# Feed-forward layer: running maximum over chunks made positive by ScalarE, output stored group by group, last group scaled on VectorE

**Trace summary.** The page is one execution under the profiler, slowest core; times in us unless marked ns, Lnnn a source line. Parts: engine busy times, 40 slices in busy tenths (PEclk is TensorE's granted clock), DMA queues, the critical chain, the costliest instruction groups (busy, mean ns, idle before and its releaser), DMA issues. The chain is left out here.

```text
span 2338.8 us, 57804 instructions
## 1 busy us (share of the span) xinstructions
PE 2115.2 (90%) x19590; PEld 1578.8 (68%) x19591; DVE 1472.2 (63%) x4145; ACT 1112.8 (48%) x2509; POOL 980.7 (42%) x1105
## 2 busy tenths in 40 slices
PE   6999999999989998999999999979969898777773
PEld 5888888888779986565566666647758787433331
DVE  5777777777656664784333333327867767777672
ACT  4666666666645442275122222216445555444542
POOL 4444444444300003344566666652123433145554
PEclk9999999999989988999899999989979999899996
DMA  4110010111000003040222222237710000000002
GB/s 137 33 31 30 30 30 30 30 30 30 30 8 10 11 10 111 1 198 18 77 87 85 88 87 85 87 124 279 240 42 11 7 9 7 3 0 1 0 0 72
DMA packets 120510, 128.80 MB, mean 55 GB/s; under 512 B 77537, under 2 KB 95074, under 8 KB 119138
## 3 DMA queue, kind: packets, MB, share of 16 engines
q1 hardware_dynamic: 104994, 87.12, 12.2%
q0 software_dynamic: 13824, 37.77, 5.1%
q10 hardware_dynamic: 1600, 2.72, 0.3%
HBM read 96.11 MB, written 27.26 MB: 53 GB/s over the span
## 5 line engine op out<-in xcount | busy, mean ns | idle before, releaser
L542 ACT ACTIVATE xa_prob<-xa_neg_s,xa_neg_max 128x256 f32<-128x256 f32 x512 | 224.5, 499 | 141.4 <-DVE xa_neg_max L420 141.4
L1904 PE MATMUL ex_ps_h<-moew_w,ex_xT 128*128 x576 | 274.9, 600 | 1.5 <-DVE ex_xT L1952 1.5
L1952 DVE COPY ex_xT<-ex_ps_x 128x256 f32<-128x256 f32 x144 | 61.1, 425 | 249.1 <-PE ex_ps_x L1911 249.1
L420 DVE CUSTOM_DVE_ANT_0 xa_neg_s<-xa_ps_s,xa_mask 128x256 f32<-128x256 f32 x512 | 191.4, 421 | 33.6 <-PE xa_ps_s L607 19.4
L1883 POOL DMA_INDIRECT ex_xg<-xn_rows,moe_in_row x144 | 139.6, 970 | 107.5 <-PE ex_ps_x L1911 98.6
L636 PEld LDWEIGHTS xa_ps_o<-xa_v,xa_probT 128*64 128x64 f32 x4096 | 141.2, 138 | 48.3 <-issue 43.0
L549 ACT ACTIVATE xa_probT<-xa_ps_s 128x512 f32<-128x512 f32 x256 | 152.0, 594 | 43.3 <-PE xa_ps_s L618 42.3
L636 PE MATMUL xa_ps_o<-xa_v,xa_probT 128*64 128x34 f32 x4096 | 170.2, 228 | 0.2 <-ACT xa_probT L549 0.2
L1937 ACT ACTIVATE ex_act_g<-ex_ps_h 128x256 f32<-128x256 f32 x144 | 55.2, 383 | 236.6 <-PE ex_ps_h L1904 236.6
L1888 POOL DMA_INDIRECT expert_outs<-moe_y,moe_out_row x144 | 142.1, 986 | 60.9 <-ACT moe_y L1941 59.1
L618 PE MATMUL xa_ps_s<-g_ident,xa_prob 128*128 128x128 f32 x1024 | 163.8, 283 | 2.7 <-ACT xa_prob L542 2.4
(11 more groups left out here) (319 smaller groups left out, 5090.1 us busy)
## 6 DMA issues: line engine op xcount, KB each, us to landing
xa_ctxT<-in_ctxT_dram SPq DMA_DIRECT2D x32, 512.0 KB, 3.6
xb_ctx_rows<-in_ctx_rows_dram SPq DMA_DIRECT2D x32, 512.0 KB, 3.7
xb_expert_y<-expert_outs SPq DMA_DIRECT2D x32, 512.0 KB, 4.4
moew_w<-in_moe_w_dram SPq DMA_DIRECT2D x8, 1024.0 KB, 11.8
xn_rows<-rs_xn SPq DMA_DIRECT2D x8, 512.0 KB, 2.9
moew_xw<-in_moe_w_dram SPq DMA_DIRECT2D x8, 512.0 KB, 19.7
out_dram<-g_x SPq DMA_DIRECT2D x1, 4096.0 KB, 13.5
g_x<-in_x_dram SPq DMA_DIRECT2D x2, 1536.0 KB, 15.3
```

The costliest lines, as they stand in the source:

```text
L420: ins = nc.vector.tensor_tensor_reduce(neg_s[:, u % 2, g, :], ps_s[j][:, g * S:(g + 1) * S], mask[:, b, :], -1.0, 3e38, ALU.add, ALU.min, ...
L542: ins = nc.scalar.activation(prob[:, u % 2, i, :], neg_s[:, u % 2, i, :], ACT.Exp, bias=neg_max[:, u % 2, i:i + 1], scale=-1.0)
L1904: mm = nc.tensor.matmul(ps_h[1 - par][:, :], xT[:, 1 - par, k, :], c.w1[:, own, k, :], start=(k == 0), stop=(k == KC - 1))
```

**Old kernel.**

| | us |
|---|---|
| median of 3 runs (lowest, highest) | 2348.63 (2345.78, 2349.60) |
| the profiled execution: its time, its span | 2340.59, 2338.8 |
| busy in the span: TensorE, VectorE, ScalarE, GpSimd | 2115.2, 1472.2, 1112.8, 980.7 |
| one group in the steady part of the feed-forward, from one joining of the maxima to the next (2121.9 to 2157.5) | 35.6 |
| busy in 2157 to 2193 (36 us): TensorE, VectorE, ScalarE, GpSimd | 26.71, 26.76, 16.97, 19.66 |
| the end: last joining of the maxima, last chunk scaled, last product done, end of the span | 2290.4, 2316.0, 2323.4, 2338.8 |

**Task.**

```python
def act_quant(x):
    scale = 127.0 / jnp.clip(jnp.max(jnp.abs(x), axis=-1, keepdims=True), 1e-05)
    return jnp.clip(jnp.round(x * scale), -128, 127) / scale
def bit_linear(x, w):            # w is rounded to -1, 0, 1 times its mean size
    xq = x + jax.lax.stop_gradient(act_quant(x) - x)
    wq = w + jax.lax.stop_gradient(weight_quant(w) - w)
    return jnp.einsum('bsd,hd->bsh', xq, wq)
...
h = bit_linear(x, w1)                       # 256 -> 1024
h = depthwise_conv1d(h.transpose(0, 2, 1), conv_w, conv_b)   # 3 taps
h = jax.nn.silu(h.transpose(0, 2, 1))
return bit_linear(h, w2)                    # 1024 -> 256
...
x = x + _L1_ffn_ref(_layernorm(x, axis=-1), ...)   # the output
```

**Patch.** The maximum over the chunks of a group is no longer reduced from four chunks at a time. After its silu, ScalarE writes the absolute value of each chunk to one of two buffers, and VectorE takes it into a running maximum: a copy for the first chunk, a two-operand maximum for the other seven. What follows on the maximum (transpose, top, scale, spread) stands one chunk later in the order of each engine. SyncE stores each group of four tiles when its last tile is updated, the last group in two halves, in place of one transfer of all 32 tiles at the end. For the last group, VectorE does the eight products by the scale and the eight additions that GpSimd did, ahead of its updates of the group before the last; GpSimd keeps those of the other seven groups.

```diff
@@ -2279,7 +2279,7 @@
             tile_steps(dve, step_and_following, lag=5, turn=4, peel=8)
 
 
-def feed_forward(nc, c, X, feed):
+def feed_forward(nc, c, X, feed, out):
 
 
 
@@ -2309,7 +2309,7 @@
         back_b = ph.sb("back_b", [P, 2, W])
         scale_b = ph.sb("scale_b", [P, 2, W])
         y = ph.sb("y", [P, 2, FC, W])
-        peak = ph.sb("peak", [P, 2, W])
+        peak, size = ph.sb("peak", [P, 2, W]), ph.sb("size", [P, 2, W])
         hq = ph.sb("hq", [P, 2, FC, W], BF16)
         ps_h = [ph.ps(f"h{i}") for i in range(2)]
         ps_y = [ph.ps(f"y{i}") for i in range(2)]
@@ -2321,11 +2321,12 @@
         back_done, back_ready = ph.sem("back_done"), ph.sem("back_ready")
         h_done, h_ready = ph.sem("h_done"), ph.sem("h_ready")
         taps_done, y_ready = ph.sem("taps_done"), ph.sem("y_ready")
+        size_ready = ph.sem("size_ready")
         silu_ready, peak_ready, peak_done = ph.sem("silu_ready"), ph.sem("peak_ready"), ph.sem("peak_done")
         top2_ready, scale2_ready = ph.sem("top2_ready"), ph.sem("scale2_ready")
         diag2_ready, scale_done, scale_ready = ph.sem("diag2_ready"), ph.sem("scale_done"), ph.sem("scale_ready")
         scaled, rounded, hq_ready = ph.sem("scaled"), ph.sem("rounded"), ph.sem("hq_ready")
-        o_done, x_updated = ph.sem("o_done"), ph.sem("x_updated")
+        o_done, x_updated, stored = ph.sem("o_done"), ph.sem("x_updated"), ph.sem("stored")
 
         def unit(s, f, ahead):
 
@@ -2333,6 +2334,15 @@
             g = s - 1 - (1 if f < ahead else 0)
             return g, (f - ahead) % FC
         block = ph.block()
+
+        @block.sync
+        def _(sp):
+            for g in range(n):
+                for half in range(1 if g < n - 1 else 2):
+                    tiles = slice(G * g, G * g + G) if g < n - 1 else slice(G * g + 2 * half, G * g + 2 * half + 2)
+                    sp.wait_ge(x_updated, tiles.stop)
+                    sp.dma_start(out.rearrange("t p e -> p t e")[:, tiles, :], X[:, tiles, :]).then_inc(stored, 16)
+            sp.wait_ge(stored, 16 * (n + 1))
 
         @block.gpsimd
         def _(pool):
@@ -2341,13 +2351,13 @@
                     if f == 2 and live(s, n) and later(s):
                         feed.inverse_std(pool, nc, s)
                     g, j = (s - 2 if f >= 6 else s - 3), (f - 6) % FC
-                    if live(g, n):
+                    if live(g, n - 1):
                         gp = (par + (f < 6)) % 2
                         pool.wait_ge(scale_ready, g + 1)
                         nc.gpsimd.tensor_tensor(y[:, gp, j, :], y[:, gp, j, :], scale_b[:, gp, :], ALU.mult)\
                             .then_inc(scaled, 1)
                     g, j = (s - 2 if f >= 7 else s - 3), (f - 7) % FC
-                    if live(g, n):
+                    if live(g, n - 1):
                         gp = (par + (f < 7)) % 2
 
 
@@ -2390,17 +2400,6 @@
                                                h[:, j % 4, :, 1:T + 1], cw[:, j, 1:2],
                                                ps_y[j % 2][:, :].rearrange("p (b t) -> p b t", t=T),
                                                ALU.mult, ALU.add).then_inc(y_ready, 1)
-                    g, half = (s - 1, 0) if f == 7 else (q, 1)
-                    if f in (3, 7) and live(g, n):
-
-                        dve.wait_ge(silu_ready, FC * g + 4 * half + 4)
-                        wait(dve, peak_done, g)
-                        V.tensor_reduce(peak[:, half, :],
-                                        y[:, (par + 1 + half) % 2, 4 * half:4 * half + 4, :].rearrange("p j t -> p t j"),
-                                        AX.X, ALU.max, apply_absolute_value=True).then_inc(peak_ready, 1)
-                        if half:
-                            dve.wait_ge(peak_ready, 3 * g + 2)
-                            V.tensor_tensor(peak[:, 0, :], peak[:, 0, :], peak[:, 1, :], ALU.max).then_inc(peak_ready, 1)
                     if f == 0 and live(s, n) and later(s):
                         feed.statistics(dve, nc, s)
                     if f == 1 and live(s, n) and later(s):
@@ -2411,7 +2410,7 @@
                     if f == 4 and live(s, n) and later(s):
                         wait(dve, diag1_ready, s)
                         feed.scale(dve, nc, s)
-                    if f == 4 and live(q, n):
+                    if f == 5 and live(q, n):
                         dve.wait_ge(peak_done, q + 1)
                         wait(dve, diag2_ready, q)
                         V.tensor_reduce(top2[:, :], ps_x[:, :].rearrange("p (i c) -> p i c", i=G), AX.X, ALU.max)\
@@ -2424,12 +2423,40 @@
                         V.tensor_scalar(scale2[:, :], scale2[:, :], 127.0, None, ALU.mult)
                         V.tensor_scalar(back2[:, par, :], top2[:, :], w_mean[:, 1:2], 1.0 / 127, ALU.mult, ALU.mult)\
                             .then_inc(scale2_ready, 1)
+                    g, j = unit(s, f, 4)
+                    if live(g, n):
+                        yp = (par + 1 + (f < 4)) % 2
+                        dve.wait_ge(size_ready, FC * g + j + 1)
+                        if j == 0:
+                            wait(dve, peak_done, g - 1)
+                            ins = V.tensor_copy(peak[:, yp, :], size[:, j % 2, :])
+                        else:
+                            dve.wait_ge(peak_ready, FC * g + j)
+                            ins = V.tensor_tensor(peak[:, yp, :], size[:, j % 2, :], peak[:, yp, :], ALU.max)
+                        ins.then_inc(peak_ready, 1)
                     if f in (1, 2) and live(last, n):
                         for i in (2 * f - 2, 2 * f - 1):
                             dve.wait_ge(o_done, G * last + i + 1)
                             V.scalar_tensor_tensor(X[:, last * G + i, :], ps_o[i % 2][:, 0:E], back2[:, par, i:i + 1],
                                                    X[:, last * G + i, :], ALU.mult, ALU.add).then_inc(x_updated, 1)
-            tile_steps(dve, step, n=n, lag=4)
+
+            def last_scaled():
+                g, gp = n - 1, (n - 1) % 2
+                dve.wait_ge(scale_ready, n)
+                for j in range(FC + 1):
+                    if j < FC:
+                        V.tensor_tensor(y[:, gp, j, :], y[:, gp, j, :], scale_b[:, gp, :], ALU.mult).then_inc(scaled, 1)
+                    if j > 0:
+                        dve.wait_ge(scaled, FC * g + j)
+                        V.tensor_scalar(y[:, gp, j - 1, :], y[:, gp, j - 1, :], rounding[:, 0:1], None, ALU.add)\
+                            .then_inc(rounded, 1)
+
+            def step_or_last(s, par):
+                if isinstance(s, int) and s == n + 2:
+                    dve.wait_ge(rounded, FC * (n - 1))
+                    last_scaled()
+                step(s, par)
+            tile_steps(dve, step_or_last, n=n, lag=4)
 
         @block.scalar
         def _(act):
@@ -2450,6 +2477,12 @@
                         act.wait_ge(back_done, s + 1)
                         wait(act, h_ready, FC * (s - 1))
                         nc.scalar.activation(back_b[:, par, :], ps_b[:, :], ACT.Copy).then_inc(back_ready, 1)
+                    g, j = unit(s, f, 4)
+                    if live(g, n):
+                        act.wait_ge(silu_ready, FC * g + j + 1)
+                        wait(act, peak_ready, FC * g + j - 1)
+                        nc.scalar.activation(size[:, j % 2, :], y[:, (par + 1 + (f < 4)) % 2, j, :], ACT.Abs)\
+                            .then_inc(size_ready, 1)
                     g, j = unit(s, f, 3)
                     if live(g, n):
                         yj = y[:, (par + 1 + (f < 3)) % 2, j, :]
@@ -2462,12 +2495,6 @@
 
                         nc.scalar.activation(hq[:, gp, j, :], y[:, gp, j, :], ACT.Identity,
                                              bias=rounding[:, 1:2]).then_inc(hq_ready, 1)
-                    if f == 4 and live(q, n):
-                        act.wait_ge(scale2_ready, q + 1)
-                        wait(act, scale_done, q)
-                        for i in range(G):
-                            ins = nc.scalar.activation(diag2[:, i, :], c.ident[:, :], ACT.Copy, scale=scale2[:, i:i + 1])
-                        ins.then_inc(diag2_ready, 1)
                     if f == 5 and live(s, n):
                         act.wait_ge(scale1_ready, s + 1)
                         wait(act, xT_done, KC * s)
@@ -2479,6 +2506,12 @@
                         for i in range(G):
                             ins = nc.scalar.activation(diag1[:, i, :], c.ident[:, :], ACT.Copy, scale=back1[:, i:i + 1])
                         ins.then_inc(diag1_ready, 1)
+                    if f == 5 and live(q, n):
+                        act.wait_ge(scale2_ready, q + 1)
+                        wait(act, scale_done, q)
+                        for i in range(G):
+                            ins = nc.scalar.activation(diag2[:, i, :], c.ident[:, :], ACT.Copy, scale=scale2[:, i:i + 1])
+                        ins.then_inc(diag2_ready, 1)
```

(16 more changed lines are left out.)

**Effect.** New time over old: 0.9821, so faster.

The changed kernel takes 2306.16 us (median; 2303.88 to 2307.72) against 2348.05 us before: a ratio of 0.9821, 95% interval 0.9808 to 0.9834, so 42 us or 1.8% less. The forecast was 32 us less.

What follows compares the result with a forecast made beforehand. No engine was held to be full in the steady feed-forward; TensorE and VectorE hold each other up. Savings of 15 + 6 + 11 = 32 us from 2348.6 gave 2317 us, range 2290 to 2352.

Steps and rivals of the forecast that it cites:

- The bound of the steady part: Steady feed-forward: no engine is full; TensorE waits 4.4 us a group for the joined maximum, most of which goes.
- A gain of 2 us a group, 15 us in all: Steady feed-forward: without the long VectorE blocks and most of TensorE's wait, 2 us less a group, 15 us in all.
- The price of working beside GpSimd: VectorE's copy and maxima: about half fall into GpSimd's runs at 1 us more each, some 9.5 us a group.
- The strongest rival: Feed-forward: each maximum waits until GpSimd's run ends, losing about 40 us, time about 2372 us; slower was given 0.17.
- Nothing at the last maximum: End of the feed-forward: the last maximum still meets GpSimd's run, so no gain was counted there.
- The last scaling: Last group on VectorE: 9 us saved, 3 us given back because the group before the last waits for its updates.
- The store: End of the kernel: the 13.5 us store shrinks to one of 256 KB, estimated 2.5 us, saving 11 us.

**Why the direction and the range held, and the sum was 10 us short.**

The kernel became 42 us faster because three waits of the feed-forward got shorter, each shown by undoing it alone. With one transfer of the output at the end put back, the changed kernel takes 9.6 us more (11.0 us in the trace, from the start of the layer's work to the end); with the last group scaled on GpSimd again, 10.1 us more (9.1 us in the trace); with the two long reductions of a group and their old place in the order again, 21.1 us more (20.9 us in the trace). The three make 41.0 us in the traces, of 42.1 us between before and after. The largest, the new way to the maximum, is two causes: the transposes of the maximum stand one chunk later in TensorE's order (12.1 us), and the maximum is taken in short pieces (8.8 us on top of that).

**The bound of the steady part: right, but only half of the wait went.** The prediction said that no engine is full there, that TensorE stands 4.4 us a group for the joined maximum, and that most of this wait goes. A group took 35.6 us before and 33.6 us after, and TensorE's wait ahead of the transposes fell from 4.5 to 2.3 us in the loop.

**A gain of 2 us a group, 15 us in all: right in size, but its cause was named only in part.** Up to the transposes of the seventh group the gain is 16.4 us. The prediction gave it to the end of the long blocks and did not count the later place. With the reductions kept and only the transposes and what follows them moved one chunk later, a loop step already takes 33.6 to 34.3 us against 35.3 to 36.5 us with the reductions in the old place: the place in TensorE's order gives most of the gain in the loop (7.3 of 8.5 us in its four steps), since TensorE then does one more chunk of products while VectorE ends the maximum (its wait fell from 4.5 to 2.35 us by this alone). Of the 20.9 us of this part of the change, the later place gives 12.1 us and the short pieces 8.8 us, most of them at the two ends of the layer. The other order, short pieces with the transposes in the old place, was not run.

**The price of working beside GpSimd: the size was right by luck, the place was not.** The prediction counted 1 us for each of about four pieces a group, 9.5 us of VectorE in all for the copy and the maxima. They took 7.0 us. About four maxima of a group are held up, but by 0.1 to 0.8 us each: a maximum takes 0.93 us where it takes 0.68 us with GpSimd nearly idle (it scales and rounds only one column of 512 in each chunk), 1.8 us a group; but the normalisations of the next group, which the prediction left out, now fall into GpSimd's run and take 3.76 us in place of 1.37 us. The two make 4.2 us a group, near the 4 us counted, for another reason. Timeline of the changed kernel (start, us):

```profile
2218.81 3.76 DVE L2058 TENSOR_SCALAR ffw_xn<-g_x,ffw_mv,ffw_rstd 128x256 f32 x4
...
2218.94 1.17 POOL L2365 TENSOR_TENSOR ff_y<-ff_y,ffw_rounding 128x512 f32<-128x512 f32 x1
...
2220.07 1.31 POOL L2357 TENSOR_TENSOR ff_y<-ff_y,ff_scale_b 128x512 f32<-128x512 f32 x1
2221.34 1.08 POOL L2365 TENSOR_TENSOR ff_y<-ff_y,ffw_rounding 128x512 f32<-128x512 f32 x1
2222.50 0.68 DVE L2435 TENSOR_TENSOR ff_peak<-ff_size,ff_peak 128x512 f32<-128x512 f32 x1
```

And of the kernel with the reductions and the later transposes:

```profile
2160.32 1.04 POOL L2364 TENSOR_TENSOR ff_y<-ff_y,ffw_rounding 128x512 f32<-128x512 f32 x1
2160.92 0.99 DVE L2412 TENSOR_TENSOR ff_peak<-ff_peak 128x512 f32<-128x512 f32 x1
2161.83 1.37 DVE L2058 TENSOR_SCALAR ffw_xn<-g_x,ffw_mv,ffw_rstd 128x256 f32 x4
```

There a reduction of 3.7 us, which GpSimd does not hold up, lies beside the end of GpSimd's run, and the normalisations come just after it. In the changed kernel they come while the run still goes on, and the last maximum and TensorE's transposes wait behind them. That is where much of the gain of the new maximum goes in the loop: with GpSimd nearly idle a step takes 30.2 us with the running maximum and 34.3 us with the reductions in the old place; with GpSimd at work, 33.6 and 35.6 us. GpSimd's work takes 27.5 us of the changed kernel's time and 9.7 us of the one with the reductions. These figures hold more than the held-up instructions: with GpSimd nearly idle the granted clock of a loop step was 1.00 in place of 0.95 in the kernel with the running maximum, and ScalarE did not wait for GpSimd's chunks. The Trainium skill, "SBUF — State Buffer", section "Who interferes with whom", says that VectorE contends with GpSimd in operations with two inputs in the local memory and in copies and scalings of the fast kind, and not in reductions. The traces agree: with GpSimd nearly idle a reduction took 3.68 us and with it at work 3.72 us, while a maximum of the running kind (two inputs) took 0.68 and 0.93 us, and a normalisation (a scaling) 0.41 and 0.94 us.

**The strongest rival, that each maximum waits out GpSimd's whole run and the time is 2372 us: did not come.** The longest of 56 maxima took 1.52 us. The joining of 3.55 us, on which it rested, stayed the only wait of its kind. In the kernel before it ended only after three of GpSimd's instructions (start, us):

```profile
2286.63 1.05 POOL L2355 TENSOR_TENSOR ff_y<-ff_y,ffw_rounding 128x512 f32<-128x512 f32 x1
2286.89 3.55 DVE L2403 TENSOR_TENSOR ff_peak<-ff_peak 128x512 f32<-128x512 f32 x1
2287.63 1.27 POOL L2347 TENSOR_TENSOR ff_y<-ff_y,ff_scale_b 128x512 f32<-128x512 f32 x1
2288.85 1.04 POOL L2355 TENSOR_TENSOR ff_y<-ff_y,ffw_rounding 128x512 f32<-128x512 f32 x1
```

In the changed kernel GpSimd's additions grew too, from 1.04 to 1.23 us in the mean (before, then after, by line):

```profile
L2355 POOL TENSOR_TENSOR ff_y<-ff_y,ffw_rounding 128x512 f32<-128x512 f32 x55 | 57.4, 1043 | 0.0
```

```profile
L2365 POOL TENSOR_TENSOR ff_y<-ff_y,ffw_rounding 128x512 f32<-128x512 f32 x56 | 68.8, 1228 | 0.0
```

So there each maximum got its turn between two of GpSimd's instructions.

**Nothing at the last maximum: this step failed.** It was said to meet GpSimd's run still. It does, but it waits for one instruction and not for the run: the step before the last transposes fell from 27.5 to 20.0 us, where two reductions of 3.7 us and the joining of 3.55 us gave way to maxima of 0.7 to 1.5 us. Of the 7.5 us, 2.3 us are there even with the two reductions put back (25.2 us, the joining took 1.34 us), though that kernel lost as much ahead of the step: up to the last transposes it took 278.3 us against 278.6 us before. With the transposes a chunk later the step took 22.2 us, so the later place gives 3.0 us and the short pieces 2.2 us. Behind the step 3.3 us went back between the transposes and the spread scale (small VectorE operations held up by GpSimd, one of 1.30 us in place of 0.22 us, and ScalarE's diagonals now behind a pass that waits for GpSimd). The term was 4.2 us, not 0.

**The last scaling, 9 us less 3 us given back: the first term about right, the second too large.** From the spread scale to the last product the gain is 9.9 us. VectorE took 8.1 us for the 16 operations where 9.5 us were counted. TensorE's products of the group before the last do wait behind them, but cost only some 0.6 us by an estimate: the 48 products ended at 2300.01 us, and 32 of them at the 6.56 us of before, begun when the last chunk came at 2292.80, would have ended at 2299.4 us. With the last group back on GpSimd the 32 products took 5.66 us; by that figure the price is 1.5 us. The difference goes with the clock. Windows of the changed kernel (us; busy time of TensorE, weight loads, VectorE, ScalarE, GpSimd; then the granted clock, the DMA share and GB/s):

```profile
2292.30:2296.00 3.70, 3.63 (x18) 2.53 (x19) 0.82 (x3) 0.51 (x1) 0.00 (x0) 0.50 0.00 0
2296.00:2300.00 4.00, 4.00 (x32) 3.11 (x30) 1.92 (x4) 0.00 (x0) 0.00 (x0) 0.88 0.46 155
```

and of the kernel before:

```profile
2316.80:2320.00 3.20, 3.16 (x15) 2.19 (x16) 0.48 (x1) 0.00 (x0) 0.00 (x0) 0.50 0.00 0
2320.00:2323.40 3.40, 3.40 (x19) 2.21 (x16) 0.97 (x2) 0.00 (x0) 0.00 (x0) 0.59 0.00 0
```

0.50 is the lower of the two levels, 1.2 GHz. In the changed kernel TensorE had stood still for 3.9 us ahead of this batch and before for 10.2 us; the clock returned most of the way to 2.4 GHz within the batch in the first case (0.88) and hardly in the second (0.59).

**The store, 11 us: right.** The last half group of 256 KB lands in 2.1 us (2.5 us were estimated; stores of 512 KB in the kernel before landed in 2.9 us), and the stretch behind the last product shrank by 11.6 us.

So the sum of 32 us (15 + 0 + 6 + 11) met 42.1 us (16.4 + 4.2 + 9.9 + 11.6). Of the 10.1 us that were missing, 8.1 us lie in two terms, the last maximum (4.2 us) and what the last scaling gives back (3.9 us).

**What to carry to other kernels.**

When TensorE waits in the loop for a result of VectorE, try first to put its use one unit later in TensorE's order: this alone gave 12.1 of the 20.9 us that the new maximum is worth here, with the same instructions. Cutting a long VectorE reduction into two-input pieces trades an operation that does not wait for GpSimd for some that do; count also the neighbours whose place in GpSimd's run shifts with it, which cost more here (2.4 us a group) than the pieces themselves (1.8 us). The end of a program is worth its own sum: the last group's engine and the last transfer gave 20 of 42 us, and neither touched the steady part.

**What the hardware showed beyond the forecast.**

- VectorE and GpSimd hold each other up by turns. Beside GpSimd's run an operation of VectorE on 128x4 elements took 1.30 us in place of 0.22 us, and additions of GpSimd took up to 1.50 us in place of 1.04 us.
- Which of the two goes on when GpSimd's instructions follow without a gap is not settled by these runs: one joining of the kernel before got in after the first of them (1.39 us), one waited through three (3.55 us), and in the changed kernel none of 56 maxima took over 1.52 us. The Trainium skill, "SBUF — State Buffer", section "Who interferes with whom", says of the ports that the two engines share that they are an exclusive lock, and of VectorE's two-port modes that whoever issues first has them for the whole instruction while the other is blocked. A joining has two inputs and is not of these modes. Its 3.55 us, 2.9 us over the 0.69 us of the quickest one, exceed the wait for a single instruction of GpSimd (1.3 us); the maxima of the changed kernel, held up by 0.8 us at most, do not.
- Identical code ahead of the feed-forward ended between 2011.9 and 2019.6 us in eight traces, so differences of under 8 us between single spans say nothing here. The stretch from the rounding of the weights to the last transposes was 254.6 to 254.9 us in the three kernels that have the same code for it. Shorter parts are not always as exact: up to the first transposes the same code took 42.2 us before and 43.7 us with the reductions put back.
- How far TensorE's granted clock falls at the transposes does not go by the wait ahead of them alone. In the 6 us from the transposes on, in the four loop steps, it was 0.72 after waits of 2.3 to 3.7 us in the changed kernel, 0.56 to 0.63 after waits of 2.4 to 2.6 us with the reductions and the later transposes, 0.72 after 4.0 to 4.1 us with the reductions and GpSimd nearly idle, and 1.00 where there was no wait, with the running maximum and GpSimd nearly idle.
